# Idle matrix products ahead of waiting steps, in the first attention stage and the first layer's ramp

## Chip, cores and metric

The program runs on all 8 cores of one Trainium2 chip. Each core works alone on its own rows and nothing is exchanged between cores, so the time of a run is that of its slowest core. Times are device microseconds (us), median of several runs; lower is better. A core has TensorE (PE, with its weight loads PEld), VectorE (DVE), ScalarE (ACT), GpSimd (POOL) and SyncE (SP, which issues the DMAs), each with its own instruction stream, joined by semaphores.

## What is computed

The input x is 4 batches of 512 tokens by 128 channels. A modulation from `silu(c) @ wmod` gives shifts, scales and gates. Then

```
h = layernorm(x) * (1 + ca) + sa
x = x + ga * first_attention(h)          # 16 heads of 8, softmax features, 64 per head
h = layernorm(x) * (1 + cb) + sb
x = x + gb * six_layers(h)               # each: local attention in windows of 32, then a gated FFN
```

The first attention, cut to its core (sums over the 512 tokens `l`, 64 features `f`, per head):

```
logits = k @ W0 - 0.5 * sum(k * k);   alpha = softmax(logits over l and f)
N = einsum(alpha, v);  D = sum(alpha over l)
phi = softmax(q @ W0 over f);  out = (phi @ N) / (phi @ D + EPS);  result = out @ Wo.T + bo
```

A layer shifts tokens by one for half of the channels, makes q, k, v (16 heads of 64), normalizes and rotates q and k, attends over the own and the previous window, projects, and adds a GELU-gated FFN.

## The kernel before

A core owns three tiles of 128 tokens (and reads a fourth for the sums over all tokens of the first attention). The program has two blocks with a barrier of all engines between them.

**First block**, `attention1_block`. The table `FIRST` writes out by hand, for PE, ACT and DVE, the order of the steps; a step is a kind and a number, such as `q_turn 1`. PE's step puts its result into a PSUM bank, and ACT or DVE reads it from there. Four banks `pU0` to `pU3` go round in the order of PE's steps (a `Ring`): before a step writes its bank, `tr.free` waits until the step four places earlier has been read out of it. Steps that matter here, in PE's order from 25 us on:

- `q_turn i` (L517): four transposes of the query features `phi`; ACT copies them out (L290). Six of them.
- `q_logits 4, 5` (L511): two products into other banks (`pL`).
- `n_sum 0, 1` (L537): the sums N and D. They wait for the weighted values `vext`, which DVE makes (L417) from the factors `comb`, which ACT exponentiates (L293). ACT's order is `q_turn 1`, an exponential of `phi`, one of the keys, then `comb`.
- `n_turn`, then for each own tile `i`: `q_ctx i` (L558, 8 small products), `q_back i` (L566), `ctx_turn i` (L572), `out i` (L577). Each takes what ACT or DVE made of the one before; the three tiles are interleaved.

After `out 2` DVE adds the residual and takes the variance (L444 to L453). The block ends with a drain of each engine and the barrier (L153).

**Second block**, `layers_block`. Its order comes from the table `TURN`: 18 units (6 layers by 3 tiles), each unit's steps placed with a lag. PE begins with `x_turn` of tile 0 (L1018, a transpose of what DVE made in L1001 and L1004), four q/k products (L1025, into banks `pH`), a v product, `x_turn` of tile 1, another v product and three q/k products of tile 1. Then come four `rope` steps (L1034, 16 transposes of the rotated q and k). Between them lie DVE's rotations (L923, L926, after ACT's squares, L814), POOL's sums (L756) and scalings (L761), and ACT's copies out of the transposes (L843, L847). These are called the ramp here; after it PE works nearly without a gap.

All matrix products of the stages above are in float32. A float32 product shows as two records in the trace, a transpose as one. PE executes its steps strictly in program order.

Of the kernel before, what the change touches and what calls it, by code (L numbers as in the profile page):

```python
# [25 lines left out]
P = 128  # L26
# [28 lines left out]
A_C, A_MOD, A_BK, A_BQ, A_K, A_Q, A_V, A_REST = 0, 1, 257, 258, 259, 387, 515, 643  # L55
# [64 lines left out]
def halves_swapped(t):  # L120
# [21 lines left out]
               ("proj_v", 0), ("weigh", 0), ("q_logits", 3), ("q_logits", 4), ("n_sum", 0), ("n_sum", 1), ("q_logits", 5),  # L142
               ("q_back", 0), ("q_back", 1), ("out", 0), ("q_back", 2), ("out", 1), ("out", 2)],
}


def attention1_block(nc, a, big, sems):

    ident = big["consts"][:, C_ID:C_ID + P]
    consts, x1s, modr = big["consts"], big["x1s"], big["modr"]  # L150
    diag, eps = consts[:, C_DIAG:C_DIAG + 2], consts[:, C_DIAG + 2:C_DIAG + 4]
    selneg = consts[:, C_SEL:C_SEL + H1]
    with ExitStack() as ctx:  # L153
        def sb(name, shape, dt=F32):
            return ctx.enter_context(nc.sbuf_tensor(name, shape, dt))

        def sem(name):
            return ctx.enter_context(nc.semaphore(name))

        x0 = sb("x0", [P, NT, D])  # L160
        att = sb("att", [P, N_ATT])
# [23 lines left out]
        def psum(name):  # L185
            return ctx.enter_context(nc.psum_tensor(name, [P, HALF], F32))

        lr = Ring(sem("lr_full"), [sem(f"lr_read{i}") for i in range(4)], [psum(f"pL{i}") for i in range(4)],
                  ("k_logits", "q_logits"), FIRST["tensor"])
        tr = Ring(sem("tr1_full"), [sem(f"tr1_read{i}") for i in range(4)], [psum(f"pU{i}") for i in range(4)],  # L190
                  ("mod", "rows", "h_turn", "proj_k", "proj_q", "key_norm", "proj_v", "q_turn", "head_max",
                   "head_spread", "n_sum", "n_turn", "q_ctx", "q_back", "ctx_turn", "out"), FIRST["tensor"])
# [266 lines left out]
        def _(pe):  # L459
            def step(kind, i):  # L460
                t, c = divmod(i, 2)
                if kind == "mod":

                    pe.wait_ge(silu_done, 1)
# [4 lines left out]
                elif kind == "rows":  # L469
# [5 lines left out]
                                     start=True, stop=True).then_inc(tr.full, 1)  # L475
# [6 lines left out]
                elif kind in ("proj_k", "proj_q"):  # L482
# [3 lines left out]
                    w, n = (A_K, L) if kind == "proj_k" else (A_Q, OWN * P)  # L486
# [8 lines left out]
                elif kind == "key_norm":  # L495
# [3 lines left out]
                    for j in range(NT):  # L499
                        last = nc.tensor.matmul(tr.bank(kind, i)[:, j * H1:(j + 1) * H1], ksq[:, j * P:(j + 1) * P],  # L500
                                                selneg, start=True, stop=True)
                    last.then_inc(tr.full, 1)
                elif kind in ("k_logits", "q_logits"):
                    src, proj = (kT, "proj_k") if kind == "k_logits" else (qT, "proj_q")
                    if i == 0:
# [6 lines left out]
                                     start=True, stop=True).then_inc(lr.full, 1)  # L512
# [17 lines left out]
                elif kind == "n_sum":  # L530
# [4 lines left out]
                    for t in range(NT):  # L535
                        for g in range(4):
# [3 lines left out]
                                                    start=(t == 0), stop=(t == NT - 1), skip_group_check=True)  # L540
# [9 lines left out]
                elif kind == "q_ctx":  # L550
# [5 lines left out]
                    for b in range(2):  # L556
                        for g in range(4):
                            last = nc.tensor.matmul(tr.bank(kind, i)[VCOLS * g:VCOLS * (g + 1), b * P:(b + 1) * P],  # L558
                                                    nxt[:, 4 * b + g], phiT[:, 2 * i + b, g * P:(g + 1) * P],
                                                    start=True, stop=True, skip_group_check=True)  # L560
# [12 lines left out]
                elif kind == "out":  # L573
# [4 lines left out]
                                     start=True, stop=True).then_inc(tr.full, 1)  # L578

            for kind, i in FIRST["tensor"]:  # L580
                step(kind, i)


def load_qkv(sp, a, big, sems, l):
# [52 lines left out]
def order_of(engine):  # L637

    turn = TURN[engine]
    lags = [lag for _, lag, _ in turn]  # L640
    return [(kind, n - lag, i) for n in range(min(lags), UNITS + max(lags)) for kind, lag, i in turn
            if 0 <= n - lag < UNITS]


PE_ORDER = order_of("tensor")


def layers_block(nc, a, big, sems, out):
    consts, identb, mask = big["consts"], big["identb"], big["mask"]
    ident = consts[:, C_ID:C_ID + P]  # L650
# [3 lines left out]
    with ExitStack() as ctx:  # L654
# [3 lines left out]
        def sem(name):  # L658
            return ctx.enter_context(nc.semaphore(name))
# [4 lines left out]
        def psum(name):  # L664
            return ctx.enter_context(nc.psum_tensor(name, [P, HALF], F32))
# [14 lines left out]
        hold = Ring(sem("hold_full"), [sem(f"hold_read{i}") for i in range(4)], [psum(f"pH{i}") for i in range(4)],  # L680
                    ("qk", "scores"), PE_ORDER)

        tr = Ring(sem("tr_full"), [sem(f"tr_read{i}") for i in range(4)], [psum(f"pT{i}") for i in range(4)],
                  ("x_turn", "v", "rope", "probs", "values", "out_w", "f_shift", "f_turn", "gate", "value", "down"),
                  PE_ORDER)

# [323 lines left out]
        def _(pe):  # L1010
            def step(kind, m, i):
                l, t = divmod(m, OWN)
                if kind == "x_turn":
                    if m < OWN:
                        pe.wait_ge(xr_ready, m + 1)
# [20 lines left out]
                elif kind == "scores":  # L1036
# [6 lines left out]
                    for g in range(HP):  # L1043
                        for w2 in (2 * i, 2 * i + 1):
# [5 lines left out]
                                                    skip_group_check=True)  # L1050
# [8 lines left out]
                elif kind == "values":  # L1059
# [7 lines left out]
                    for j in range(H // 4):  # L1067
                        block_out = tr.bank(kind, m, i)[:, j * P:(j + 1) * P].rearrange("p (c w q) -> p w c q", c=2, w=2)
                        for w2 in range(2):
                            for c in range(2):  # L1070
# [3 lines left out]
                                                        start=True, stop=True)  # L1074
                    last.then_inc(tr.full, 1)
                elif kind == "out_w":
# [4 lines left out]
                    for k in range(HP):  # L1081
                        last = nc.tensor.matmul(tr.bank(kind, m, i)[:, 0:D], oT[:, m % 2, k], wo[:, l % 2, k],  # L1082
                                                start=(k == 0), stop=(k == HP - 1))
                    last.then_inc(tr.full, 1)
                elif kind == "f_shift":
# [5 lines left out]
                                            start=True, stop=(t == 0))  # L1091
                    if t > 0:
                        last = nc.tensor.matmul(dst, consts[:, C_CARRY:C_CARRY + P], x1w[:, (m - 1) % 2, 64:P],
                                                start=False, stop=True)
# [14 lines left out]
                elif kind == "down":  # L1109
                    tr.emptied(pe, "value", m, 0)  # L1110
                    tr.free(pe, kind, m, i)
                    for k, (f0, fn) in enumerate(FT):
                        last = nc.tensor.matmul(tr.bank(kind, m, i)[:, 0:D], uT[0:fn, k],  # L1113
                                                ffn[0:fn, l % 2, F_W2 + k * D:F_W2 + (k + 1) * D],
                                                start=(k == 0), stop=(k == len(FT) - 1))
                    last.then_inc(tr.full, 1)

            for kind, m, i in PE_ORDER:
                step(kind, m, i)
# [122 lines left out]
```

## Time and profile before

| | |
|---|---|
| median of 3 runs | 421.63 us (421.15 to 421.97) |
| the profiled execution's own time | 422.08 us |
| its span on the slowest core (core 7) | 420.3 us |
| spans of the 8 cores | 414.2 to 420.3 us |
| PE / DVE / ACT / POOL busy, share of the span | 87% / 72% / 74% / 56% |
| granted PE clock, mean over core 7's span | 0.962 |

The span runs from a core's first instruction to its last, and the time has 1.8 us more around it. A busy PE is one with matrix records in flight; their ends are modelled, so a start-to-start distance is the better measure of what a product costs. The granted clock is 1.00 (2.4 GHz) or 0.50 (1.2 GHz).

### The profile page before, as it was taken

Reading aid. Unit: us, or ns where it says so; the run is one execution under the profiler, and the core shown is the slowest. Engines: PE = TensorE matmul, PEld = TensorE weight load, DVE = VectorE, ACT = ScalarE, POOL = GpSimd, SP = SyncE. Lnnn points to the kernel's source line nnn. Section 1 sums busy time; section 2 is a strip of 40 time slices with the busy share of each in tenths; the row PEclk is TensorE's granted clock in tenths of the full one; section 3 lists DMA queues with packets and bytes.
Section 4 is the critical chain, followed back from the end, with each engine's and each line's share of the span. In section 5 each row is a group of like instructions: output and inputs, shape, how many; then the busy total and the mean of one; then the engine's idle time right before and its main releaser. Section 6 shows DMA issues by size and latency. Waiting matters only on the chain. (4 is left out here: it accounts for less than half of the span.)

```text
span 420.3 us, 10809 instructions; the slowest of 8 cores (414.2 to 420.3 us)
## 1 busy us (share of the span) xinstructions
PE 366.3 (87%) x3912; PEld 257.3 (61%) x3912; DVE 302.8 (72%) x690; ACT 311.7 (74%) x579; POOL 235.7 (56%) x189
## 2 busy tenths in 40 slices
PE   2967695899999999999999999999999999997673
PEld 1434333576675758677675757676676767676463
DVE  2566667787878787787878788787868778784612
ACT  2565235689797887979798798979798797977632
POOL 7360137666574776656684656756486656555120
PEclk9998678999999999999999999999999999999977
DMA  7950003163034622253430627303443212213000
GB/s 128 296 186 2 2 18 82 44 180 90 2 102 152 163 94 58 65 188 101 122 89 8 204 86 178 87 6 102 151 112 128 74 34 70 73 30 97 6 2 6
DMA packets 16756, 38.03 MB, mean 90 GB/s; under 512 B 3264, under 2 KB 5056, under 8 KB 15936
## 3 DMA queue, kind: packets, MB, share of 16 engines
q1 hardware_dynamic: 16704, 37.34, 31.5%
q8 instruction: 32, 0.52, 0.5%
q14 instruction: 20, 0.16, 0.1%
HBM read 19.04 MB, written 0.20 MB: 46 GB/s over the span
## 5 line engine op out<-in xcount | busy, mean ns | idle before, releaser
L756 POOL TENSOR_TENSOR ts<-u 128x1024 f32<-128x1024 f32 x36 | 84.9, 2360 | 63.5 <-DVE u L926 63.1
L1025 PE MATMUL pH<-w,xT 128*128 128x512 f32 x144 | 76.3, 619 | 2.2 <-ACT xT L807 2.2
L761 POOL TENSOR_TENSOR ts<-ts,rs 128x1024 f32<-128x1024 f32 x36 | 67.7, 1902 | 10.9 <-DVE rs L916 10.9
L923 DVE TENSOR_TENSOR u<-pH,tab 128x512 f32<-128x512 f32 x72 | 49.6, 689 | 27.0 <-ACT sq L814 26.5
L767 POOL TENSOR_TENSOR pr<-pr,den 128x512 f32<-128x512 f32 x36 | 36.8, 1042 | 55.9 <-DVE den L951 55.9
L814 ACT ACTIVATE sq<-pH 128x512 f32<-128x512 f32 x72 | 42.4, 592 | 9.0 <-PE pH L1025 8.6
L926 DVE TENSOR_TENSOR u<-pH,tab 128x512 f32<-128x512 f32 x72 | 49.0, 680 | 0.0
L1034 PE MATMUL pT<-consts,ts 128*128 128x128 f32 x288 | 42.7, 284 | 4.7 <-POOL ts L761 4.7
L797 ACT ACT_TABLE_LOAD x35 | 44.9, 1283 | 0.6
L843 ACT ACTIVATE qBD<-pT 64x512 f32<-64x512 f32 x72 | 42.6, 592 | 3.3 <-PE pT L1034 2.4
L1071 PEld LDWEIGHTS pT<-pBD,vp 128*64 128x64 f32 x1152 | 36.3, 142 | 13.5 <-ACT pBD L863 13.5
L899 DVE TENSOR_REDUCE ss<-sq 128x16 f32<-128x1024 f32 x36 | 43.5, 1208 | 0.0
L1046 PEld LDWEIGHTS pH<-kT,qBD 128*64 128x64 f32 x1152 | 36.5, 138 | 9.9 <-issue 9.9
L1046 PE MATMUL pH<-kT,qBD 128*64 128x64 f32 x1152 | 41.5, 225 | 0.0
L1071 PE MATMUL pT<-pBD,vp 128*64 128x64 f32 x1152 | 39.0, 228 | 0.6 <-ACT pBD L863 0.6
L1106 PE MATMUL pT<-xnT,ffn 128*128 128x128 f32 (+1 forms) x216 | 30.0, 291 | 9.9 <-ACT xnT L875 9.9
L1034 PEld LDWEIGHTS pT<-consts,ts 128*128 128x128 f32 x288 | 33.7, 149 | 7.0 <-POOL ts L761 5.9
L1025 PE MATMUL pT<-w,xT 128*128 128x512 f32 x72 | 35.9, 595 | 0.0
L1082 PE MATMUL pT<-wo,oT 128*128 128x128 f32 x288 | 35.2, 275 | 0.7 <-ACT oT L869 0.7
L1082 PEld LDWEIGHTS pT<-wo,oT 128*128 128x128 f32 x288 | 33.6, 192 | 0.8 <-ACT oT L869 0.8
L1106 PEld LDWEIGHTS pT<-xnT,ffn 128*128 128x128 f32 (+1 forms) x216 | 25.9, 186 | 13.3 <-ACT xnT L875 13.3
L1025 PEld LDWEIGHTS pH<-w,xT 128*128 128x128 f32 x144 | 23.0, 197 | 16.9 <-ACT xT L807 13.1
(155 smaller groups left out, 616.9 us busy)
## 6 DMA issues: line engine op xcount, KB each, us to landing
vp<-vb SPq DMA_DIRECT2D x108, 128.0 KB, 2.4
w<-in_Wqkv SPq DMA_DIRECT2D x6, 1536.0 KB, 7.1
vp<-vb SPq DMA_DIRECT2D x60, 64.0 KB, 2.0
ffn<-in_ffn SPq DMA_DIRECT2D x6, 537.0 KB, 7.3
wo<-in_Wo SPq DMA_DIRECT2D x6, 512.0 KB, 6.5
rows<-in_rows SPq DMA_DIRECT2D x6, 192.0 KB, 5.7
consts<-in_consts SPq DMA_DIRECT2D x1, 384.0 KB, 9.9
att<-in_att SPq DMA_DIRECT2D x1, 320.0 KB, 7.7
```

What stands on the lines that cost most here:

```text
L756: nc.gpsimd.tensor_tensor(ts[:, i], u1[:, i], u2[:, i], ALU.add).then_inc(added[i], 1)
L761: nc.gpsimd.tensor_tensor(part, part, bcast(rs[:, i * H:(i + 1) * H], DH), ALU.mult)\
L797: nc.scalar.preload_act_table_set(name)
L899: nc.vector.tensor_reduce(ss[:, i * H:(i + 1) * H], sq[:, i].rearrange("p (h d) -> p h d", d=DH), AX.X, ALU.add).then_inc(norm_done[i], 1)
L923: nc.vector.tensor_tensor(u1[:, j, cols].rearrange("p (h d) -> p h d", d=DH), bank[:].rearrange("p (h d) -> p h d", d=DH), over_heads(tab[ ...
L926: nc.vector.tensor_tensor(u2[:, j, cols].rearrange("p (h s d) -> p h s d", s=2, d=DH // 2), halves_swapped(bank[:]), tab[:, l % 2, 2 * j + ...
L1025: nc.tensor.matmul(ring.bank(kind, m, i)[:], xT[:, l % 2, t * P:(t + 1) * P], w[:, l % 2, c * HALF:(c + 1) * HALF], start=True, stop=True) ...
L1034: last = nc.tensor.transpose(tr.bank(kind, m, i)[:, k * P:(k + 1) * P], ts[:, j, g], ident)
L1046: last = nc.tensor.matmul(hold.bank(kind, m, i)[64 * (w2 % 2):64 * (w2 % 2) + 64, 64 * g:64 * (g + 1)], qBD[:, m % 2, g, w2].rearrange("p ...
L1071: last = nc.tensor.matmul(block_out[64 * c:64 * c + 64, w2], vp[:, t * WPT + 2 * i + w2, (2 * j + c) * DH:(2 * j + c + 1) * DH], pBD[:, i, ...
L1082: last = nc.tensor.matmul(tr.bank(kind, m, i)[:, 0:D], oT[:, m % 2, k], wo[:, l % 2, k], start=(k == 0), stop=(k == HP - 1))
L1106: last = nc.tensor.matmul(tr.bank(kind, m, i)[0:fn, k * P:(k + 1) * P], ffn[:, l % 2, first + f0:first + f0 + fn], xnT[:], start=True, sto ...
```

## The change

PE gets extra matrix products, here called idle products: identity times 256 columns of constant data, float32, written to the bank that the step behind them will overwrite. Nothing reads them. There are 31 in the first block ahead of 15 of its steps, 6 after its last step, and in the second block 4 ahead of the first `x_turn` and 16 ahead of the first `rope` step: 57 in all. In front of each group stands the same `tr.free` wait for the bank as in the step itself (after `out 2`: a wait for a bank of the `pL` ring).

```diff
+FIRST_SPINS = {("q_turn", 1): 6, ("n_sum", 0): 3, ("q_turn", 3): 4, ("q_ctx", 0): 2, ("q_back", 0): 2, ("q_ctx", 1): 2,
+               ("ctx_turn", 0): 1, ("out", 0): 1, ("q_back", 1): 2, ("q_ctx", 2): 2, ("ctx_turn", 1): 1, ("out", 1): 1,
+               ("q_back", 2): 2, ("ctx_turn", 2): 1, ("out", 2): 1}
+
+def spin(nc, bank, ident, data, n):
+    for _ in range(n):
+        nc.tensor.matmul(bank[:, 0:2 * P], ident, data, start=True, stop=True, skip_group_check=True)
...
             def step(kind, i):
                 t, c = divmod(i, 2)
+                if (kind, i) in FIRST_SPINS:
+                    tr.free(pe, kind, i)
+                    spin(nc, tr.bank(kind, i), ident, att[:, A_REST:A_REST + 2 * P], FIRST_SPINS[kind, i])
...
             for kind, i in FIRST["tensor"]:
                 step(kind, i)
+            lr.emptied(pe, "q_logits", 4)
+            spin(nc, lr.bank("q_logits", 4), ident, att[:, A_REST:A_REST + 2 * P], 6)
...
+SPINS = {("x_turn", 0, 0): 4, next(step for step in PE_ORDER if step[0] == "rope"): 16}
...
                 l, t = divmod(m, OWN)
+                if (kind, m, i) in SPINS:
+                    tr.free(pe, kind, m, i)
+                    spin(nc, tr.bank(kind, m, i), ident, consts[:, 0:2 * P], SPINS[kind, m, i])
```

PE's instructions around `q_turn 1` before, with what each waits for (`tr1_read3` tells that bank `pU3` has been read out, `phi_ready` that an exponential of `phi` is done, `vw_ready` that the weighted values are there):

```order
L528 MATMUL pU2<-dm,ones 128x16 [waits tr1_read2,zeros_and_ones,dm_ready]
L517 MATMUL pU3<-consts,phi 128x128 [waits tr1_read3,phi_ready]
L517 MATMUL pU3<-consts,phi 128x128 x3
L511 MATMUL pL0<-att,qT1 128x512 [waits lr_read0]
L511 MATMUL pL1<-att,qT1 128x512 [waits lr_read1]
L517 MATMUL pU0<-consts,phi 128x128 [waits tr1_read0,phi_ready]
L517 MATMUL pU0<-consts,phi 128x128 x3
L537 MATMUL pU1<-lg,vext 32x128 [waits tr1_read1,vw_ready,e_ready]
```

The same place now (lines moved by 14; L155 is the idle product):

```order
L542 MATMUL pU2<-dm,ones 128x16 [waits tr1_read2,zeros_and_ones,dm_ready]
L155 MATMUL pU3<-att,consts 128x256 [waits tr1_read3]
L155 MATMUL pU3<-att,consts 128x256 x5
L531 MATMUL pU3<-consts,phi 128x128 [waits tr1_read3,phi_ready]
L531 MATMUL pU3<-consts,phi 128x128 x3
L525 MATMUL pL0<-att,qT1 128x512 [waits lr_read0]
L525 MATMUL pL1<-att,qT1 128x512 [waits lr_read1]
L531 MATMUL pU0<-consts,phi 128x128 [waits tr1_read0,phi_ready]
L531 MATMUL pU0<-consts,phi 128x128 x3
L155 MATMUL pU1<-att,consts 128x256 [waits tr1_read1]
L155 MATMUL pU1<-att,consts 128x256 x2
L551 MATMUL pU1<-lg,vext 32x128 [waits tr1_read1,vw_ready,e_ready]
```

Six idle products stand between `head_spread` and `q_turn 1` and wait for the same bank as `q_turn 1`; three stand ahead of `n_sum 0`.

PE at the end of the first block and the start of the second, before (`UNCONDITIONAL_BRANCH` marks the ends of the blocks, with drain and barrier between them):

```order
L577 MATMUL pU0<-att,cxT 128x128
L572 MATMUL pU1<-consts,cx 128x128
L577 MATMUL pU2<-att,cxT 128x128
L153 UNCONDITIONAL_BRANCH
L1009 UNCONDITIONAL_BRANCH
L1018 MATMUL pT0<-consts,xr 128x128
L1025 MATMUL pH0<-w,xT 128x512
```

And now:

```order
L155 MATMUL pU0<-att,consts 128x256
L591 MATMUL pU0<-att,cxT 128x128
L155 MATMUL pU1<-att,consts 128x256
L586 MATMUL pU1<-consts,cx 128x128
L155 MATMUL pU2<-att,consts 128x256
L591 MATMUL pU2<-att,cxT 128x128
L155 MATMUL pL0<-att,consts 128x256 x6
L164 UNCONDITIONAL_BRANCH
L1027 UNCONDITIONAL_BRANCH
L155 MATMUL pT0<-consts 128x256 x4
L1039 MATMUL pT0<-consts,xr 128x128
L1046 MATMUL pH0<-w,xT 128x512
```

One idle product stands ahead of each of the last three steps, six stand between `out 2` and the block's end, and four after the barrier, ahead of `x_turn`.

## Rows read from the trace of the kernel before

**Rows 1.** Spans and mean granted clock of two cores (1.0 is 2.4 GHz)

```profile
core 0: 418.0 us, clock 0.966
...
core 7: 420.3 us, clock 0.962
```

**Rows 2.** Stretches of core 7: length, PE busy (records), granted clock, DMA share, GB/s

```profile
29.80:33.20 3.40, 3.40 (x11) 0.50 0.01 2
...
40.04:46.87 6.83, 6.25 (x48) 0.50 0.00 0
...
50.28:57.11 6.83, 5.27 (x7) 0.50 0.00 0
...
67.35:70.76 3.41, 3.18 (x14) 0.50 0.10 26
```

**Rows 3.** Timeline of PE, core 7: start, us, engine, work, [idle before, releaser]

```profile
25.82 0.66 PE L517 MATMUL pU<-consts,phi 128*128 128x128 f32 x4
...
29.68 0.98 PE L517 MATMUL pU<-consts,phi 128*128 128x128 f32 x4 [1.81 <-DVE vext L372]
...
33.80 1.95 PE L537 MATMUL pU<-lg,vext 128*32 128x128 f32 x64 [0.26 <-issue]
35.74 0.66 PE L517 MATMUL pU<-consts,phi 128*128 128x128 f32 x4
...
39.37 0.65 PE L558 MATMUL pU<-phiT,nxt 128*32 128x128 f32 x16 [0.47 <-ACT nxt L300]
```

**Rows 4.** Timeline of ACT, core 7, same stretch

```profile
30.70 0.60 ACT L290 ACTIVATE phiT<-pU 128x512 f32<-128x512 f32 x1 [1.75 <-PE pU L517]
...
36.43 0.60 ACT L290 ACTIVATE phiT<-pU 128x512 f32<-128x512 f32 x1 [0.75 <-PE pU L517]
```

**Rows 5.** Timeline of DVE, core 7, same stretch

```profile
32.94 0.76 DVE L417 TENSOR_TENSOR vext<-vext,comb 128x576 f32<-128x576 f32 x1 [3.40 <-ACT comb L293]
```

**Rows 6.** Timeline of PE, core 7: products of the layers at the full clock

```profile
58.22 1.02 PE L1025 MATMUL pT<-w,xT 128*128 128x512 f32 x2
59.07 0.27 PE L1018 MATMUL pT<-consts,xr 128*128 128x128 f32 x1
```

**Rows 7.** Timeline of PE, core 0, the first stage's last steps

```profile
28.35 1.09 PE L517 MATMUL pU<-consts,phi 128*128 128x128 f32 x4 [1.81 <-DVE vext L372]
...
32.57 2.91 PE L537 MATMUL pU<-lg,vext 128*32 128x128 f32 x64
35.41 0.66 PE L517 MATMUL pU<-consts,phi 128*128 128x128 f32 x4
...
38.89 0.64 PE L558 MATMUL pU<-phiT,nxt 128*32 128x128 f32 x16 [0.74 <-ACT nxt L300]
...
45.22 0.49 PE L577 MATMUL pU<-att,cxT 128*128 128x128 f32 x2 [0.37 <-ACT cxT L304]
```

**Rows 8.** Timeline of PE, core 7, end of the first stage, start of the layers

```profile
48.19 0.49 PE L577 MATMUL pU<-att,cxT 128*128 128x128 f32 x2 [0.37 <-ACT cxT L304]
51.20 0.47 PE L1018 MATMUL pT<-consts,xr 128*128 128x128 f32 x1 [2.52 <-DVE xr L1004]
52.31 6.07 PE L1025 MATMUL pH<-w,xT 128*128 128x512 f32 x8 [0.65 <-ACT xT L807]
```

**Rows 9.** Timeline of DVE, core 7, end of the first stage, start of the layers

```profile
49.92 0.15 DVE L453 TENSOR_SCALAR x_var<-x_mean 128x1 f32<-128x1 f32 x1
50.40 0.35 DVE L1001 SCALAR_TENSOR_TENSOR xr<-x1s,x_mean,modr 128x128 f32<-128x128 f32 x1 [0.33 <-PEq L153]
...
55.05 0.69 DVE L923 TENSOR_TENSOR u<-pH,tab 128x512 f32<-128x512 f32 x1 [2.62 <-ACT sq L814]
```

**Rows 10.** Timeline of PE, core 7, the ramp's products and transposes

```profile
60.04 2.79 PE L1025 MATMUL pH<-w,xT 128*128 128x512 f32 x6
67.58 3.58 PE L1034 MATMUL pT<-consts,ts 128*128 128x128 f32 x16 [4.75 <-POOL ts L761]
```

**Rows 11.** Timeline of POOL, core 7, the ramp

```profile
59.63 2.36 POOL L756 TENSOR_TENSOR ts<-u 128x1024 f32<-128x1024 f32 x1 [8.71 <-DVE u L926]
```

## The prediction

> **What bounds the kernel now.** First I read spans and clocks of the cores [rows 1]: cores 0 and 7 are 2.3 us apart, and the mean granted clock is 0.966 and 0.962, so what the clock withholds is a few per cent of PE's time. Then the stretches by granted clock [rows 2]: on core 7 PE has 1.2 GHz in four stretches that all lie in the first 71 us, with 2.4 GHz between them. Then the timelines of PE, ACT and DVE there, for what ends each wait. These 71 us are a chain: few products per step, each read by ACT or DVE before the next can start. The layers behind them run at a steady pace, so I take a shift of the ramp's end to come out at the end one to one. I follow that shift on core 7, and then on core 0, where the clock falls elsewhere.
>
> **The price of one idle product.** A float32 product of 128x512 takes 59.07 - 58.22 = 0.85 us from start to start at the full clock [rows 6]; one with 256 columns is half of it, 0.43, and at the half clock 0.85. So the 57 products are 24 us of PE time at the full clock. The question is only how much of it lies in waits.
>
> The Trainium skill (TensorE: Matmul & The Clock Gate, "Back-to-back issue gap") gives 262 cycles at full clock for 256 columns, from which I estimate 0.11 us; the row contradicts it for these float32 products, and by it the sum would come out on the other side (first rival).
>
> **Part by part, core 7.**
>
> *q_turn 1, six products.* PE is idle 1.81 us ahead of it, until DVE has read bank pU3 [rows 3]. The idle products go to the same bank and wait for the same read, so they start at 29.68, where the step itself could have started, and none of them lies in the wait. In that wait nothing changes, so the clock should fall at 29.8 as it did, and come back at 33.2, since PE is as busy as it was in between [rows 2]: 3.54 us at the half clock are 4.15 products, the other 1.85 take 0.79, and q_turn 1 starts at 34.0. It then takes 0.66 instead of 0.98 [rows 3] and ends at 34.67, not 30.66: **+4.0**. Bounds: all six at the full clock +2.2, all at the half clock +5.1. ACT stands idle until this step is there [rows 4]; the exponential that makes `comb` is behind that copy in ACT's order, DVE's weighting waits for `comb` [rows 5], and n_sum waits for DVE. So it is on the path.
>
> *n_sum 0, three products.* n_sum started 3.14 us after q_turn 1's end (33.80 - 30.66). By then PE has done q_logits at the full clock; q_turn 2 follows ACT's copy of q_turn 1, 0.60 [rows 4], and an exponential of the same size, so about 1.2 us after q_turn 1's end, and takes 0.5; 1.3 of idle products end about 3.0 after it. **0**, at worst 0.3.
>
> *q_turn 3, four products.* n_sum starts at 33.80 and q_turn 3 at 35.74, without an idle row [rows 3]. ACT waits 0.75 for q_turn 3 [rows 4], and its next exponential, which PE's q_turn 4 needs, is behind it. So all of 4 x 0.43 is on the path: **+1.7**. The clock was already full here and gives nothing back.
>
> *q_ctx 0, two products.* PE waits 0.47 for ACT's copy and, by start-to-start distances, has 0.6 free [rows 3]; 0.85 would be too much by 0.25, but n_turn itself waits less behind the later q_turn 4. **0**, at worst 0.25.
>
> *From q_ctx 0 to out 2, sixteen products.* Core 7 needs 48.19 - 39.37 = 8.82 us, most of it at 0.50 [rows 2, 3, 8]; core 0 has the full clock there and needs 45.22 - 38.89 = 6.33 [rows 7]. PE's own work is some 30 transposes or slots of small products, 0.12 each by (0.66 - 0.27) / 3 [rows 3, 6]: 3.6 us. With 6.8 of idle products PE has 10.4 us to do in a row, more than the chain needs, so it becomes the bound: **+1.6** on core 7, although its clock doubles, and +4.1 on core 0.
>
> *Six products after out 2.* The block's barrier waits until PE has finished. Out 2's products started at 48.19 and took 0.49; DVE's last operation ended at 50.07 [rows 8, 9]. 1.4 us of cover against 2.56: **+1.15**.
>
> *Four before x_turn.* DVE begins at 50.40 when the barrier opens and x_turn starts at 51.20 [rows 8, 9]: 0.85 of cover against 1.7: **+0.85**. x_turn then takes 0.27 instead of 0.47 [rows 6, 8]: **-0.2**.
>
> *The ramp.* The first q/k products ran at the half clock [rows 2]. DVE's first rotation came 55.05 - 52.31 = 2.74 us after the first product's start, POOL's first addition 7.3 after it [rows 8, 9, 11]. At the full clock the first product is 0.85 sooner, and the next two, for which DVE also waited, come faster than DVE takes them, about 0.95 more: the addition starts at 5.5. From there to the first rope step it is 67.58 - 59.63 = 7.95 [rows 10, 11], so that could start 13.5 after the first product instead of 15.3. But sixteen idle products, 6.8 us, stand ahead of it. PE ends its nine products, 0.86 each, 7.8 after the first; 7.8 + 6.8 = 14.6. The wait of 4.75 us [rows 10] doesn't cover them, and 1.1 of the gain of 1.8 is lost. What is left is 0.6, and the first four transposes at the full clock give 0.4, after which ACT's copies pace the ramp as before: **-1.0**.
>
> **Sum.** 4.0 + 1.7 + 1.6 + 1.15 + 0.85 - 0.2 - 1.0 = +8.1, so core 7 has 428.4 us of span. On core 0 the six products start at 28.35; its clock was half until it ran through n_sum, which took 2.84 to the start of q_turn 3 instead of 1.94 [rows 7]. There all six cost 5.1, n_sum gives back 0.9, the tail costs 4.1: 5.1 - 0.9 + 1.7 + 4.1 + 1.15 + 0.85 - 0.2 - 1.0 = +10.8, from 418.0 to 428.8. The cores come out alike, since PE's row of work sets the pace on each. 428.6 is 8.3 above the span of 420.3. The profiled execution took 422.08 with 1.8 around its span, which gives 430.4; the median of the runs is 0.45 lower, so I predict **430.0 us**.
>
> **Rivals.**
>
> *The idle products fit into waits (faster).* Place: from q_ctx 0 to out 2. Core 0's way with no idle product shows the price there: 8.82 becomes 6.33 on core 7, and core 0 has 6.33 - 3.6 = 2.7 us free for sixteen of them. So from 0.17 us a product down they cost nothing in that tail, and the ramp gives its 1.8 + 0.4 + 0.2 whole; some 0.4 is lost ahead of q_turn 1 and q_turn 3. Core 0 then gains 2.0 (416.0), core 7 some 4.5 (415.8), and the time is about 417.4. For it: the clock is lost in the very waits that the change fills. Against it: 0.43 a product [rows 6], and the wait for the bank. By the Trainium skill's issue gap, above, this would be the case. 5%.
>
> *The clock doesn't fall ahead of q_turn 1, or comes back sooner.* Then six products cost 2.2 instead of 4.0 or 5.1: about 427.5. For it: core 7 starts them 0.1 us ahead of the fall. Against it: PE does nothing new before 29.68. 13%.
>
> *The clock falls once more in the first stage.* On core 7 it fell at 40.04 [rows 2], after PE had been waiting between small steps. The wait between q_turn 3 and q_turn 4 is still there. A half clock over a stretch of the PE-bound tail as long as the shortest one [rows 2], 3.4 us, costs 1.7 or more: 432. For it: no idle product stands ahead of q_turn 4. Against it: more than 9 us of them stand around it. 10%.
>
> *The change doesn't do what it says.* PE's listed order has the 57 products, so that they vanish is under 1%; that they don't run in the waits but behind them, at q_turn 1, is my forecast.
>
> **Chances and range.** Forecast, 428.8 to 431.5, 71%; sooner clock 13%; second fall 10%; faster 5%; some meeting within 0.2%, which is about what a measurement of this kernel can tell from no change, 1%. Faster 0.05, same 0.01, slower 0.94. For 8 in 10 the range takes in the forecast, most of the sooner clock, and the bounds that add up (0.3 at n_sum, 0.25 at q_ctx 0, 1.1 at q_turn 1 on core 7): 427.0 to 432.3.
>
> **What would show it.** In the changed profile: six pairs of L155 records that start where DVE's read of pU3 ends, at about 29.7, mostly at 0.50, and q_turn 1 about 4 us later; four between n_sum and q_turn 3, with ACT's wait for q_turn 3 grown by 1.7; a PE without idle time from q_ctx 0 to out 2, 10.4 us apart on both cores; the clock at 1.00 from about 33 or 35 us to the end of the ramp; DVE's first operation behind the barrier waiting for PE's drain; rope starting when the sixteenth product ends, not when POOL's scaling does. I would be wrong if the L155 records lay well under 0.43 us apart in pairs, if the bank wait ended earlier than `q_turn 1` did, or if the layers' pace behind the ramp took up the shift.

## Result and profile after

| | before | after |
|---|---|---|
| median of 4 runs | 421.39 us (420.82 to 421.97) | 431.67 us (431.32 to 432.27) |
| profiled execution | 422.08 us | 431.32 us |
| its span, slowest core | 420.3 us (core 7) | 429.5 us (core 0) |
| spans of the 8 cores | 414.2 to 420.3 us | 427.6 to 429.5 us |

The ratio is 1.025, with a 95% interval of 1.022 to 1.028: slower by about 10.3 us. In some executions of the kernels below, pairs of cores were granted 0.81 of the clock for some 160 us and took some 20 us longer; the readings below come from executions and cores without that, except where it is named.

Spans and clocks of the changed kernel, the lines that answer to [rows 1]:

```profile
core 0: 429.5 us, clock 0.977
...
core 7: 427.7 us, clock 0.978
```

The clock rose and the time rose with it. The stretches by clock answer to [rows 2]; the columns are length, PE busy (records), granted clock, DMA share and GB/s. Core 0:

```profile
27.76:34.59 6.83, 5.99 (x16) 0.50 0.02 4
34.59:61.41 26.82, 25.17 (x222) 1.00 0.00 1
```

Core 7:

```profile
27.00:30.41 3.41, 3.35 (x8) 0.50 0.03 7
30.41:58.58 28.17, 26.52 (x229) 1.00 0.00 1
```

Of the four stretches at 1.2 GHz that core 7 had in the first 71 us, only the one around `q_turn 1` is left. From there to the end of the ramp the idle products hold the clock as they should. What they cost stands in PE's timeline of core 0, which answers to [rows 3, 7]:

```profile
24.59 0.66 PE L531 MATMUL pU<-consts,phi 128*128 128x128 f32 x4
...
28.60 5.49 PE L155 MATMUL pU<-att,consts 128*128 128x256 f32 x12 [1.72 <-DVE vext L383]
33.88 0.95 PE L531 MATMUL pU<-consts,phi 128*128 128x128 f32 x4
...
36.53 1.46 PE L155 MATMUL pU<-att,consts 128*128 128x256 f32 x6
37.96 1.96 PE L551 MATMUL pU<-lg,vext 128*32 128x128 f32 x64
39.85 2.00 PE L155 MATMUL pU<-att,consts 128*128 128x256 f32 x8
41.68 0.60 PE L531 MATMUL pU<-consts,phi 128*128 128x128 f32 x4
...
45.16 0.64 PE L572 MATMUL pU<-phiT,nxt 128*32 128x128 f32 x16
...
48.27 0.65 PE L572 MATMUL pU<-phiT,nxt 128*32 128x128 f32 x16
48.84 0.70 PE L155 MATMUL pU<-att,consts 128*128 128x256 f32 x2
49.38 0.27 PE L586 MATMUL pU<-consts,cx 128*128 128x128 f32 x1
...
56.23 0.49 PE L591 MATMUL pU<-att,cxT 128*128 128x128 f32 x2
56.55 2.76 PE L155 MATMUL pL<-att,consts 128*128 128x256 f32 x12
59.61 1.97 PE L155 MATMUL pT<-consts 128*128 128x256 f32 x8 [0.30 <-PEq L164]
61.41 0.27 PE L1039 MATMUL pT<-consts,xr 128*128 128x128 f32 x1
62.33 3.70 PE L1046 MATMUL pH<-w,xT 128*128 128x512 f32 x8 [0.65 <-ACT xT L825]
...
70.32 7.07 PE L155 MATMUL pT<-consts 128*128 128x256 f32 x32
77.23 1.91 PE L1055 MATMUL pT<-consts,ts 128*128 128x128 f32 x16
```

The first group (L155, six products as twelve records) begins after the wait of 1.72 us, not in it, and takes 5.28 us to `q_turn 1`. On core 7 the same two rows show part of the group at the full clock, 4.33 us:

```profile
27.06 4.50 PE L155 MATMUL pU<-att,consts 128*128 128x256 f32 x12 [1.72 <-DVE vext L383]
31.39 0.60 PE L531 MATMUL pU<-consts,phi 128*128 128x128 f32 x4
```

Between `q_ctx 0` at 45.16 and `out 2` at 56.23 none of PE's rows, most of them left out here, has an idle time. The wait ahead of the first `rope` transposes (4.56 us on core 0 before, 4.75 on core 7 [rows 10]) is gone, since 32 records stand in it and run past its end.

ACT on core 0 shows who pays for the six; it answers to [rows 4]:

```profile
34.87 0.60 ACT L301 ACTIVATE phiT<-pU 128x512 f32<-128x512 f32 x1 [7.16 <-PE pU L531]
...
36.83 0.24 ACT L304 ACTIVATE comb<-comb 128x64 f32<-128x64 f32 x1
```

ACT stands idle for 7.16 us, against 1.93 on the same core before (1.75 on core 7). `comb` is behind that copy, and DVE's weighting and then `n_sum` behind `comb`.

Start-to-start distances, after minus before, add up to the whole shift. The predicted ones are grouped from the terms on record; those before core 0's `x_turn` are in [rows 3, 7, 8, 10], the others from the same timeline further on (the scores are the products behind `rope`, L1046 of the kernel before; core 0 before: `q_turn 0` 24.42, `x_turn` 48.22, first `rope` 64.89, first scores 69.86; core 7: scores 72.77).

| from - to | predicted, core 0 / 7 | measured, core 0 | measured, core 7 |
|---|---|---|---|
| start - `q_turn 0` | 0 / 0 | +0.2 | -2.4 |
| `q_turn 0` - `n_sum` | +5.1 / +4.0 | +5.2 | +3.7 |
| `n_sum` - `q_turn 3` | +0.8 / +1.7 | +0.9 | +1.8 |
| `q_turn 3` - `q_ctx 0` | 0 / 0 | 0.0 | -0.2 |
| `q_ctx 0` - `out 2` | +4.1 / +1.6 | +4.7 | +2.3 |
| `out 2` - `x_turn` | +2.0 / +2.0 | +2.2 | +2.2 |
| `x_turn` - first `rope` | -0.8 / -0.8 | -0.9 | -0.6 |
| first `rope` - first scores | -0.4 / -0.4 | -0.3 | -0.5 |
| first scores - end | 0 / 0 | -0.5 | +1.1 |
| span | +10.8 / +8.1 | +11.5 | +7.4 |

### The profile page after: what moved, and what is told of

Same layout as the page of the kernel before. It is cut to its first block and busy times, and to the rows that moved or that the text cites. A ratio compares the mean times of both kernels' runs of the same rounds, so it can differ in the third digit from the quotient of the medians.

```text
span 429.5 us, 11037 instructions; the slowest of 8 cores (427.6 to 429.5 us)
## 1 busy us (share of the span) xinstructions
PE 383.9 (89%) x4026; PEld 275.2 (64%) x4026; DVE 302.9 (71%) x690; ACT 311.3 (72%) x579; POOL 235.8 (55%) x189
## 5 line engine op out<-in xcount | busy, mean ns | idle before, releaser
L1046 PE MATMUL pH<-w,xT 128*128 128x512 f32 x144 | 73.9, 600 | 2.2 <-ACT xT L825 2.2
L1055 PE MATMUL pT<-consts,ts 128*128 128x128 f32 x288 | 41.0, 276 | 0.0
L1046 PE MATMUL pT<-w,xT 128*128 128x512 f32 x72 | 35.9, 595 | 0.0
L1055 PEld LDWEIGHTS pT<-consts,ts 128*128 128x128 f32 x288 | 32.5, 144 | 1.3
L1077 PEld LDWEIGHTS pT<-consts,pr 128*128 128x128 f32 x144 | 16.7, 143 | 25.3 <-POOL pr L785 21.7
```

The lines of the kernel that those rows point to most:

```text
L1046: nc.tensor.matmul(ring.bank(kind, m, i)[:], xT[:, l % 2, t * P:(t + 1) * P], w[:, l % 2, c * HALF:(c + 1) * HALF], start=True, stop=True) ...
L1055: last = nc.tensor.transpose(tr.bank(kind, m, i)[:, k * P:(k + 1) * P], ts[:, j, g], ident)
```

## Experiments

**Theory:** each float32 idle product takes 0.43 us of PE (0.85 at the half clock); the first six lie on the path whole because they wait for the bank whose release ends the wait of `q_turn 1` too, and the tail (`q_ctx 0` to `out 2`) becomes PE-bound. **Rivals:** the time is lost to something other than PE time (the waits on banks, the barrier); or the products fit and the clock is at fault. Diffs are against the changed kernel unless said.

**1. Only the six ahead of `q_turn 1`**, and **2. the same six in a bank that is free in the wait.**

```diff
 q1_only:
+FIRST_SPINS = {("q_turn", 1): 6}
-            spin(nc, lr.bank("q_logits", 4), ...)
+SPINS = {}
 q1_in_wait, further:
-                    tr.free(pe, kind, i)
-                    spin(nc, tr.bank(kind, i), ...)
+                    lr.free(pe, "q_logits", 4)
+                    spin(nc, lr.bank("q_logits", 4), ...)
```

> Of the 57 idle products only the six ahead of q_turn 1 are left, behind the same wait for bank pU3. My theory (they cannot run in the wait, since they wait for what ends it): the first L155 record starts where q_turn 1 started, about 1.8 us of PE idle time stay ahead of it, and q_turn 1 comes 3.9 to 5.4 us later; where n_sum ran at the half clock before it gets 0.9 back; time about 425.4 us (424.3 to 426.5). Rival (the wait holds them and the clock they keep pays): q_turn 1 at most 0.8 us later, time 421.4 or below.

> The same six idle products at the same place in PE's order, but into bank pL0, which has been read out long before, so that they run in the 1.8 us of waiting. My theory (the bank's wait is what makes them dear): 6 x 0.43 = 2.56 us against 1.81 of idle time, q_turn 1 starts about 0.8 us later (up to 2.5 if the clock is half by then), its transposes take 0.66 and n_sum 1.95; time within 1.0 us of the kernel before, 421.4 (420.5 to 422.6). Rival (PE work at that place costs its full length wherever it waits): about as much as q1_only, 425.

Alone, the six give 426.19 us in the median of the three executions without the clock of 0.81 (426.45 with the fourth, of 444.25), against 421.46 of the kernel before: ratio 1.011 (1.007 to 1.015). PE of core 0:

```profile
26.67 5.49 PE L153 MATMUL pU<-att,consts 128*128 128x256 f32 x12 [1.72 <-DVE vext L381]
31.95 0.88 PE L529 MATMUL pU<-consts,phi 128*128 128x128 f32 x4
```

Again 5.28 us from the first product to `q_turn 1`. In the free bank, on core 2, they begin right behind the step ahead of them:

```profile
25.37 0.39 PE L540 MATMUL pU<-dm,ones 16*128 16x16 f32 x2 [0.89 <-DVE dm L415]
25.69 2.86 PE L153 MATMUL pL<-att,consts 128*128 128x256 f32 x12
28.39 0.60 PE L529 MATMUL pU<-consts,phi 128*128 128x128 f32 x4
```

From `q_turn 0` to `q_turn 1` it is 4.6 to 4.9 us on the four cores whose clock stayed full and 6.4 on the others, against 3.7 to 4.1 before and 8.0 to 9.3 with the wait on the bank. So the bank wait decides where the products lie, as the theory says. The time did not follow; it came out where the rival had put it, though the stage did not: 425.28 us, ratio 1.009 (1.006 to 1.012), although seven of eight cores of the profiled execution had 415.8 to 419.1. The eighth, core 3, had 424.5, and its clock tells why:

```profile
30.98:41.22 10.24, 6.90 (x105) 1.00 0.01 2
41.22:58.28 17.06, 12.71 (x65) 0.50 0.00 1
```

After a stretch in which PE was busy for 6.90 of 10.24 us, its clock fell and stayed at 0.50 for 17 us, through the tail and into the ramp. Products in one wait did not carry the clock over the next ones here, and the slowest of eight cores sets the time. In the other five executions, too, the slowest core took 421.3 to 424.1 us at a mean clock of 0.95 or 0.96. My expectation of the time missed this.

**3. Only the products of the layers** (four ahead of `x_turn`, sixteen ahead of `rope`), run twice.

```diff
+FIRST_SPINS = {}
-            spin(nc, lr.bank("q_logits", 4), ...)
```

> None in the first block; the 4 ahead of the first x_turn and the 16 ahead of the first rope step stay. My theory: the clock falls around the barrier as before, so the four run at half, 3.4 us against 0.85 of cover, x_turn about +2.5 (0.9 where the clock is still full); PE is then busy without a gap, so the q/k products get the full clock after a part of them; rope starts with the sixteenth product's end; sum +0.5 to +1.5, time about 422.5 us (421.5 to 423.5). Rival (they lie in waits): x_turn as before, ramp 2.4 us shorter, 419.

> The kernel of layers_only once more, since its first 56 us went as expected and then all cores showed a granted clock of 0.81 until 219 us in the profile. If that comes with this program, it is there again, at 440 to 443 us. If not, 422 to 424 us: x_turn 2.2 us later where its four products have the half clock, 1.0 where they have the full one, and the ramp 1.0 shorter.

The first time gave 442.60 us; in its profile all cores have the clock of 0.81 from about 56 us on, so only the first 56 us can be read. Of the second, one execution of two is without it, of 423.38 us. Core 0 there:

```profile
44.96 0.49 PE L589 MATMUL pU<-att,cxT 128*128 128x128 f32 x2 [0.37 <-ACT cxT L313]
47.16 3.21 PE L153 MATMUL pT<-consts 128*128 128x256 f32 x8 [1.71 <-PEq L162]
50.16 0.42 PE L1035 MATMUL pT<-consts,xr 128*128 128x128 f32 x1
51.22 3.70 PE L1042 MATMUL pH<-w,xT 128*128 128x512 f32 x8 [0.65 <-ACT xT L821]
...
66.12 1.91 PE L1051 MATMUL pT<-consts,ts 128*128 128x128 f32 x16
```

`out 2` to `x_turn` takes 5.20 us, not 3.0: the four cost 2.2 here, since without the first stage's products the clock was at 0.50 when they ran. In exchange the q/k products of this core run at the full clock, and the first `rope` step starts 14.9 us after them, as in the changed kernel. That holds on four cores (0, 5, 6, 7); on the other four the half clock lasts into the q/k products, and `rope` starts 16.7 to 16.8 us after them.

**4. Only the sixteen products from `q_back 0` to `out 2`.**

```diff
+FIRST_SPINS = {("q_back", 0): 2, ("q_ctx", 1): 2, ...}
-            spin(nc, lr.bank("q_logits", 4), ...)
+SPINS = {}
```

> Only the sixteen from q_back 0 to out 2. My theory (PE becomes the bound there): PE has no idle time from q_back 0 on, and from q_ctx 0 to out 2 it takes 10.4 to 11.1 us on all cores at the full clock, against 6.3 to 8.8 before; up to 2 more where a stretch of half clock falls on them; x_turn starts and the ramp runs as before, since PE still waits 2.5 us ahead of x_turn; time about 425.5 us (423.5 to 427). Rival (sixteen products fill idle time and hold the clock): 6.3 us on all cores, time 420 or below.

425.50 us in the median of the three executions without the clock of 0.81 (426.58 with the fourth, of 441.87), ratio 1.012 (1.007 to 1.018). Core 1, at the full clock:

```profile
38.19 0.64 PE L572 MATMUL pU<-phiT,nxt 128*32 128x128 f32 x16 [0.74 <-ACT nxt L311]
...
49.25 0.49 PE L591 MATMUL pU<-att,cxT 128*128 128x128 f32 x2
```

That is 11.06 us, the same as in the changed kernel (11.07) and on cores 5 and 7. Core 6 needs 11.46, as PE still waits for ACT once there, and the four cores with a stretch at 0.50 in it need 12.7 to 12.9. A stretch that takes the same time whatever stands ahead of it is bound by PE's own row of work.

**5. The same 57 products, cheaper**: identity and mask in bfloat16, 256 columns.

```diff
+                    spin(nc, tr.bank(kind, i), big["identb"][:], over_heads(big["mask"][:, 1], 4), FIRST_SPINS[kind, i])
...
+                    spin(nc, tr.bank(kind, m, i), identb[:], over_heads(mask[:, 1], 4), SPINS[kind, m, i])
```

> The 57 idle products at the places of the change, but bfloat16 identity times bfloat16 mask, 256 columns, one record each. My theory (the price of a product against its wait decides): 0.11 us each at the full clock and 0.21 at half, a quarter of before; 0.7 to 1.3 lost ahead of q_turn 1, 0.4 ahead of q_turn 3, q_ctx 0 to out 2 at most 7 us, nothing lost at the barrier, x_turn and rope; time 418 to 422.5 us, 420 if the clock is held as in the change, 422 if such short products don't hold it. Rival (extra products at these places delay whatever they cost, by waits and weight loads): 0.3 us or more each, 427 or above.

This takes away the disputed cost: number, places, banks and waits stay. Core 2, which kept clear of the 0.81:

```profile
39.97 0.64 PE L572 MATMUL pU<-phiT,nxt 128*32 128x128 f32 x16 [0.52 <-ACT nxt L311]
...
46.81 0.49 PE L591 MATMUL pU<-att,cxT 128*128 128x128 f32 x2 [0.26 <-ACT cxT L315]
47.13 0.82 PE L155 MATMUL pL<-mask,identb 128*128 128x256 bf16 x6
49.00 0.60 PE L155 MATMUL pT<-mask,identb 128*128 128x256 bf16 x4 [1.05 <-PEq L164]
49.81 0.33 PE L1039 MATMUL pT<-consts,xr 128*128 128x128 f32 x1 [0.21 <-DVE xr L1022]
...
60.48 1.91 PE L155 MATMUL pT<-mask,identb 128*128 128x256 bf16 x16
65.39 3.53 PE L1055 MATMUL pT<-consts,ts 128*128 128x128 f32 x16 [3.01 <-POOL ts L779]
```

The tail takes 6.84 us instead of 11.07, `x_turn` comes 3.00 us after `out 2` instead of 5.18, and `rope` waits for POOL again. From `q_turn 0` to `q_turn 1` it is 4.5 to 5.3 us on the eight cores, against 8.0 to 9.3 in the changed kernel. So the losses in these places are PE time and not the waits on banks or the barrier, which are unchanged. But products this short did not hold the clock: on core 2 it is 0.50 from 51.4 to 54.8 us, over the q/k products, and from 65.1 to 68.5, where the `rope` transposes take 3.53 us instead of 1.91; all eight cores have a stretch at 0.50 around `rope`. The run as a whole gave 438.83 us and missed my expectation, with the clock of 0.81 on six cores of the profiled execution; the other two have spans of 417.8 and 416.9 us, where the changed kernel has 427.6 to 429.5 and the kernel before 414.2 to 420.3. Sixteen of these products take some 0.12 us each (1.91 / 16). The Trainium skill (TensorE: Matmul & The Clock Gate, "Back-to-back issue gap") gives 262 cycles for 256 columns at 2.4 GHz, from which I estimate 0.11 us: this trace agrees for bfloat16; for float32 the changed kernel's differs, where sixteen took 77.23 - 70.32 = 6.9 us, 0.43 each.

**6. The changed kernel once more.**

> The changed kernel itself beside these: 431.7 us as before if the 0.81 doesn't come with it, and the same chain of delays: q_turn 1 +5.3, q_turn 3 +1.8, q_ctx 0 to out 2 11.1 us, x_turn 5.2 us after out 2.

432.26 us, ratio 1.025 (1.018 to 1.032): the result repeats in another set of runs. The stages repeat too: on all eight cores of both profiles the tail takes 11.07 us and `out 2` to `x_turn` 5.18.

**7. All but the six ahead of `q_turn 1`.**

```diff
-FIRST_SPINS = {("q_turn", 1): 6, ("n_sum", 0): 3, ...}
+FIRST_SPINS = {("n_sum", 0): 3, ...}
```

> The change without the six idle products ahead of q_turn 1; the other 51 stay. My theory: q_turn 1 starts where it did in the kernel before, 5.3 us sooner than in the change; n_sum 0's three products meet a half clock on part of the cores and give 0.5 to 1.5 of that back; everything behind is as in the change (q_turn 3 +1.8, q_ctx 0 to out 2 11.1 us, x_turn 5.2 us after out 2); time about 427.5 us (426.5 to 429). Rival (the six pay for themselves by keeping the clock): 431 or above.

The one execution of four without the clock of 0.81 took 429.42 us (median 447.28): 2.25 less than the changed kernel's median, where the six alone had cost 4.8. Core 0 shows the larger part of why:

```profile
26.38 1.09 PE L531 MATMUL pU<-consts,phi 128*128 128x128 f32 x4 [1.82 <-DVE vext L383]
...
30.31 2.20 PE L155 MATMUL pU<-att,consts 128*128 128x256 f32 x6
32.44 1.95 PE L551 MATMUL pU<-lg,vext 128*32 128x128 f32 x64
```

`n_sum` starts 6.06 us after `q_turn 1`, against 4.22 before and 4.08 in the changed kernel. Its three products now meet the half clock for most of their time (0.50 from 24.98 to 31.80 us), behind `q_logits` at the half clock, and no longer fit. My expectation had put 0.5 to 1.5 us on this, where it is 2.0, and its range ended at 429.

**8. Without the six after `out 2` and the four ahead of `x_turn`**, twelve ahead of `rope`.

```diff
-            spin(nc, lr.bank("q_logits", 4), ...)
-SPINS = {("x_turn", 0, 0): 4, next(step for step in PE_ORDER if step[0] == "rope"): 16}
+SPINS = {next(step for step in PE_ORDER if step[0] == "rope"): 12}
```

> The first stage's 31 idle products stay, the six behind out 2 and the four ahead of x_turn are gone, and 12 instead of 16 stand ahead of rope. My theory: DVE sets the barrier again, x_turn 3.0 us after out 2 instead of 5.2 (-2.2); the clock is still full there after so short a wait, so the ramp begins alike; rope then starts about 13.4 us after the first q/k product instead of 14.9 (-1.5), set by POOL; together about 428 us (427 to 429.5) where the granted clock stays at 1.00 behind the ramp. Rival (the ten hold the clock for the ramp): the clock falls at the barrier, x_turn and the first q/k products run at half, and 1.5 to 2.5 of it are lost again, 430.5.

Core 0, which did not get the 0.81 (span 426.7 us; the median of the runs, 448.01, holds it):

```profile
54.57 0.49 PE L591 MATMUL pU<-att,cxT 128*128 128x128 f32 x2
57.57 0.47 PE L1037 MATMUL pT<-consts,xr 128*128 128x128 f32 x1 [2.51 <-DVE xr L1020]
58.69 6.19 PE L1044 MATMUL pH<-w,xT 128*128 128x512 f32 x8 [0.65 <-ACT xT L823]
```

The 2.2 us at the barrier are back (3.00 us). But the eight q/k records take 6.19 us instead of 3.70: the clock fell at 56.9 and came back at 63.7. So the ten products did keep the clock for the ramp, as the rival had it, and my expectation of a full clock there missed; they were too long for the cover of about 1.4 and 0.85 us there. What the clock is worth there can be read beside `fit` below, which has five products around the barrier and the same twelve ahead of `rope`: from `x_turn` to the first `rope` step it takes 14.5 us on the six cores without the 0.81, against 16.8 here on core 0 and 15.8 to 15.9 on the other three such cores (1, 6, 7). So to lose the clock costs 1.3 to 2.3 us there, about as much as the ten products (2.2).

**9 to 11. Fewer products, each sized to its wait.** `fit` has 25 in all: four at `q_turn 1` in the free bank, four more in the first stage, three after `out 2`, two ahead of `x_turn`, twelve ahead of `rope`. `fit_half` leaves out those around the barrier and has ten ahead of `rope`; `fit_first` has only the eight of the first stage.

```diff
+FIRST_SPINS = {("q_turn", 1): 4, ("q_turn", 4): 2, ("q_ctx", 0): 1, ("ctx_turn", 2): 1}
+                if (kind, i) == ("q_turn", 1):
+                    lr.free(pe, "q_logits", 4)
...
 fit:
+SPINS = {("x_turn", 0, 0): 2, next(step for step in PE_ORDER if step[0] == "rope"): 12}
 fit_half:
+SPINS = {next(step for step in PE_ORDER if step[0] == "rope"): 10}
 fit_first:
+SPINS = {}
```

> Idle products only where PE waits and ahead of the wait, no more than it holds: four ahead of q_turn 1 into the free bank pL0, two ahead of q_turn 4 (1.2 us of waiting), one ahead of q_ctx 0 and of ctx_turn 2, three after out 2 (1.4 us of cover), two ahead of x_turn (0.85), twelve ahead of rope (5.1 us against about 5.7). My theory (only the overhang of the products costs): no step starts more than 0.3 us later than its inputs allow, and where the clock holds, the tail takes 6.3 us, the ramp is 2.2 us shorter; time about 419 us (417 to 421). Rival (the clock falls in the light tail or at the barrier in spite of them, on one of eight cores at least): the four to seven products that run at half clock overhang, and the slowest core ends at 421.5 to 425.

> The first block of fit (eight idle products in waits), none behind out 2 nor ahead of x_turn, ten ahead of rope. My theory: first block as in fit, q_ctx 0 to out 2 6.7 us, n_sum at the full clock, 0.5 to 2 us less than before on the slower cores; the clock falls at the barrier, the q/k products begin at half as before and cost what they did; rope's transposes at full, -0.4; time about 419.8 us (418.5 to 421.5), and the granted clock of 0.81 that fit showed from 55 us on stays away, if it comes from q/k products that start at the full clock. Rival (0.81 comes with the idle products themselves, wherever they stand): 436 as in fit.

> fit_half without its ten idle products ahead of rope: eight products in waits of the first stage are all that is left. My theory (idle products in waits cost nothing and keep the clock for what follows in the stage): first block as in fit_half, out 2 19.8 to 21.5 us after q_turn 0 against 20.4 to 22.4 before; the ramp as before; time about 420 us (418.5 to 421.5), and if the granted clock of 0.81 behind the ramp comes with the products ahead of rope, no core shows it. Rivals: it shows it all the same (436); or the stage gains nothing, 421.5 or above.

`fit` has one execution without the clock of 0.81, of 417.47 us, 3.7 below the median of the kernel before (421.18); but the median of its eight is 436.83. In the profiled one six cores have 413.2 to 417.0 us, and the pair 4, 5 has 434.3 and 434.9. Stretches of core 4:

```profile
29.00:55.11 26.11, 21.80 (x188) 1.00 0.01 2
55.11:217.85 162.74, 157.39 (x1498) 0.81 0.35 92
```

`fit_half` went the same way in all of its eight (437.96 us; cores without it 414.8 to 418.1). On core 4, which had the 0.81, the first q/k products start at 0.50, so the guess that q/k products starting at the full clock bring it on fell, and with it my expectation of 419.8 us. `fit_first` never had it in twelve executions: 422.26 us against 421.84, ratio 1.001 (0.998 to 1.003), no difference, where I had expected 420. The first stage is shorter on five of the cores (19.7 to 20.0 us from `q_turn 0` to `out 2`; 20.4 to 22.4 before; 21.5 on the other three), but what follows gives it back. Core 0:

```profile
53.91:64.15 10.24, 6.07 (x15) 1.00 0.33 84
64.15:70.98 6.83, 6.15 (x23) 0.50 0.11 29
```

The half clock over the `rope` steps lasts 6.8 us there and on the other seven, 3.4 on seven of eight cores before [rows 2], and from the first `rope` to the scores it takes 5.9 us instead of the 5.0 of core 0 before. From the scores to the end it is 349.2 to 349.5 us on the eight cores, against 347.2 to 348.2 on seven of them before: each now has one more stretch at 0.50, at about 76 or 380 us, which before only core 6 had (349.1). No version here reliably beats the kernel before.

## Why the prediction came out as it did

The forecast, slower because the products are too long for the waits, held; 431.67 us lies in the range, 1.67 above the number. Of that, 0.9 is span (429.5, not 428.6), and 0.8 the profiled execution against the median: it lay 0.45 above the median before and 0.35 below it after, and I had carried the first over.

- **Price of a product, 0.43 us:** right (0.43 ahead of `rope`, 0.47 in the tail). The first rival, that they fit from 0.17 us down, is refuted for float32. The bfloat16 run comes near it without reaching it: at 0.12 us a product the tail took 6.84, not 6.33, and the two cores without the 0.81 have spans of 417.8 and 416.9, where the rival had put 416.0 and 415.8 with the clock held.
- **`q_turn 1`:** right in place and size. The two cores fell on two sides of the working: 5.2 on core 0 with the half clock throughout, 3.7 on core 7, where the six took 27.06 to 31.39 us, 4.33, as worked out. Running them in a free bank left 0.7 to 1.0 us of it on the four cores whose clock stayed full, and 2.3 to 2.6 on the others. The second rival (clock held or back sooner) did not occur: 0.50 stands ahead of `q_turn 1` on all eight cores.
- **`n_sum`, 0:** right, but only because the six ahead of it had brought the clock back; without them it costs 1.8 us on core 0. Terms that share a clock don't add.
- **`q_turn 3`, +1.7:** 1.8. **`q_ctx 0`, 0:** 0.0 and -0.2.
- **`q_ctx 0` to `out 2`, 10.4 us of PE work:** the mechanism was right, PE-bound and equal on all cores, but the term was mis-sized: it took 11.07. By start-to-start distances the steps' own work takes 3.6 us of it, as worked out, and the sixteen products 7.4 instead of 6.8, or 0.47 each: at some of the changes between them and the steps 0.1 more goes by (the single one at 48.84 takes 0.54 to the step behind it). That is 0.6 of the 0.7 by which core 0 missed. What those 0.1 us are is open.
- **Around the barrier, +1.15 and +0.85:** DVE's first operation behind it came 1.19 later relative to `out 2` (59.62 - 56.23 against 47.42 - 45.22), and `x_turn` 1.0 more. The second is mis-sized by 0.15: the four took 1.80 us, not 1.7.
- **Ramp, -1.0:** POOL's first addition came 5.61 us after the first q/k product (5.5 worked out), the nine products ended after 8.0 (7.8), and `rope` began after 14.9 (14.6), when the sixteenth product ended. The gain was 0.9 us on both cores, x_turn's 0.2 aside.
- **"A shift comes out one to one":** within 0.5 on core 0 and 1.1 on core 7, where another stretch at 0.50, from 388.8 to 392.2 us, stands near the end. Five of the eight cores of the changed kernel have one there and need 348.5 to 349.1 us from the first scores to the end, against 347.6 on the three without. That core 7 came so near its +8.1 is in part luck: from `q_turn 0` to the first scores it lost 8.7, and its earlier start (-2.4), which nothing in the forecast covers, and this stretch (+1.1) made 7.4 of it. The prediction's "all lie in the first 71 us" was also misread: core 7 had three more stretches at 0.50 before, from 398.4 us on; they all came 7.4 us later, with the rest. The third rival, a further fall in the first stage, did not occur in the changed kernel; in `q1_in_wait`, with fewer products around, it did.

## What to carry to other kernels

Price a keep-busy product by a row of its own type and width, and count the cover of each wait to the moment when the step behind it could have started: where the release of a bank is what ends that step's wait, as at `q_turn 1`, a product that waits for the same bank has no cover at all. Where a group gives the clock back to the next, the parts don't add, so test them apart and together. On eight cores a clock that is held on seven is worth nothing, since the slowest sets the time.

## Not expected of the hardware

A granted clock of 0.81 came on pairs of neighbouring cores (4 and 5 of `fit`, all but 2 and 3 of the bfloat16 kernel), from 55 to 69 us on, for about 160 us, and cost such a core 18 to 20 us. In `q1_only` one pair had it from 17 us on already, and another for some 20 us near the end. It was there in all or most executions of every kernel here with products ahead of `rope`, except the changed kernel, which never had it in six; of the kernels without them it came in one of four of `q1_only` and `tail_only` each, and in none of six of `q1_in_wait` and twelve of `fit_first`. The kernel before is not free of something like it: in three of its 52 executions beside these runs it took 451 to 467 us, with mean clocks of 0.79 to 0.91 on the four cores 0 to 3 or 4 to 7; no trace here shows them. On core 4 of `fit` it began at 55.11 us, before those products could run. The Trainium skill (TensorE: Matmul & The Clock Gate, "Seeing it yourself") describes 13/16 of the clock, granted to a whole die under dense products; the level agrees; the extent in these traces is a pair, and it ended after some 160 us with the layers still running. Which property of these kernels brings it on is open: no run here tells it apart.
